# Digits of tile 1 on GpSimd, widening of tiles 1 and 2 on ScalarE, and a split last one-hot block of tile 0

**Profiler page.** The page is one execution under the profiler, slowest core; times in us unless marked ns, Lnnn a source line. Parts: engine busy times, 40 slices in busy tenths (PEclk is TensorE's granted clock), DMA queues, the critical chain, the costliest instruction groups (busy, mean ns, idle before and its releaser), DMA issues.

```text
span 140.2 us, 3418 instructions
## 1 busy us (share of the span) xinstructions
PE 133.7 (95%) x1508; PEld 107.4 (77%) x1508; DVE 112.2 (80%) x106; ACT 65.7 (47%) x142; POOL 24.4 (17%) x17
## 2 busy tenths in 40 slices
PE   5999799999899999999999999999999999999991
PEld 5899677878667887878878886788687876888870
DVE  2999999999999999799987999699969995010032
ACT  3488897671329505670538231950477053710210
POOL 2269999980000000000000000000000000000000
PEclk9999999999999999999999999999999999999999
DMA  3999992000000200010002000200020000200004
GB/s 72 369 314 319 353 369 101 0 5 0 0 0 5 96 0 5 25 71 0 0 0 96 0 0 5 91 5 0 0 91 5 0 0 5 91 0 5 0 2 181
DMA packets 7386, 9.39 MB, mean 67 GB/s; under 512 B 644, under 2 KB 6120, under 8 KB 7372
## 3 DMA queue, kind: packets, MB, share of 16 engines
q1 hardware_dynamic: 7228, 9.04, 19.6%
q10 hardware_dynamic: 144, 0.13, 0.3%
HBM read 6.61 MB, written 2.56 MB: 65 GB/s over the span
## 4 chain that ended last, share of the span: by engine, by line
PE 71%; DVE 5%; issue 0%
PE acc L380 44%; PE counts L363 14%; PE fin L412 11%; DVE hot L213 4%; PE acc L407 1%; PE counts L417 1%; DVE y L278 1%
## 5 line engine op out<-in xcount | busy, mean ns | idle before, releaser
L213 DVE TENSOR_TENSOR hot<-lows,digit_bank 100x4096 bf16<-100x4096 bf16 (+1 forms) x25 | 71.9, 2877 | 5.1 <-ACT highs L285 4.9
L380 PE MATMUL acc<-w_parts,bits 128*128 128x512 f32 x280 | 70.4, 399 | 0.0
L300 ACT ACTIVATE bits<-counts 128x440 fp32r<-128x440 f32 (+1 forms) x96 | 44.7, 546 | 53.2 <-PE counts L363 53.2
L380 PEld LDWEIGHTS acc<-w_parts,bits 128*128 128x128 f32 x280 | 50.2, 188 | 10.0 <-issue 0.4
L363 PEld LDWEIGHTS counts<-hot 100*128 100x128 bf16 x1024 | 28.7, 96 | 7.5 <-issue 5.1
L363 PE MATMUL counts<-hot 100*128 100x40 bf16 x1024 | 31.3, 180 | 0.8 <-DVE hot L213 0.6
L213 DVE TENSOR_TENSOR hot<-highs,digit_bank 100x1280 bf16<-100x1280 bf16 (+1 forms) x25 | 24.9, 998 | 0.0
L176 POOL TENSOR_TENSOR w_parts<-w_place,w_parts 128x1024 fp32r<-128x1024 f32 x10 | 23.5, 2393 | 5.9 <-ACT w_parts L292 5.9
L412 PE MATMUL fin<-w_s,hT 128*128 128x512 f32 (+1 forms) x56 | 16.4, 432 | 0.0
L225 DVE TENSOR_TENSOR h<-acc,h_high 128x256 f32<-128x256 f32 x8 | 3.3, 418 | 14.2 <-ACT h_high L309 14.2
L412 PEld LDWEIGHTS fin<-w_s,hT 128*128 128x128 f32 x56 | 9.3, 190 | 6.4 <-issue 5.8
(11 more groups left out here) (28 smaller groups left out, 24.4 us busy)
## 6 DMA issues: line engine op xcount, KB each, us to landing
w_place<-w SPq DMA_DIRECT2D x10, 512.0 KB, 9.8
out<-y SPq DMA_DIRECT2D x7, 312.5 KB, 2.5
w_s<-w SPq DMA_DIRECT2D x1, 625.0 KB, 8.3
ids_i<-ids SPq DMA_DIRECT2D x1, 350.0 KB
b_s<-b SPq DMA_DIRECT2D x1, 312.5 KB, 7.6
out<-y ACTq DMA_DIRECT2D x1, 128.0 KB, 2.2
out<-y SPq DMA_DIRECT2D x1, 128.0 KB, 2.1
out<-y SPq DMA_DIRECT2D x1, 56.5 KB, 2.2
```

The lines of the kernel that those rows point to most:

```text
L213: last = nc.vector.tensor_tensor(hot[:, lo:hi, at:at + width].rearrange("m b (v w) -> m b v w", w=2), digits[:, rows, :].unsqueeze(2).broa ...
L300: nc.scalar.activation(bits[:, t % 2, :, lo:hi], counts[:, step % COUNT_SLOTS, 0:(hi - lo) * HI].rearrange("p (b k) -> p k b", k=HI), ACT. ...
L380: last = nc.tensor.matmul(acc[:, half * BANK:(half + 1) * BANK], bits[:, half, k, :], w_parts[:, k].rearrange("p x d -> p (x d)"), start=( ...
```

**Old kernel.**

- time, median of 3: 141.91 us (141.85 to 142.06)
- profiled execution, its time / its span: 141.98 us / 140.2 us
- TensorE products, busy: 133.7 us (95%)
- VectorE, busy: 112.2 us (80%)
- ScalarE, busy: 65.7 us (47%)
- GpSimd, busy: 24.4 us (17%)
- granted TensorE clock, all slices: 9 tenths or more
- ScalarE, one chunk's high part (L292), mean: 1069 ns
- GpSimd, one chunk's low part (L176), mean: 2393 ns

**Computes.**

```python
bipr = jnp.zeros((b, n + 1), jnp.float32)              # b = 1024, n = 5000
bipr = bipr.at[jnp.arange(b)[:, None], x].set(1.0)     # x: 1024 x 100 ids
bipr = bipr[:, :-1]
h = bipr @ W1.T + b1                                   # W1: 256 x 5000
return h @ W2.T + b2                                   # W2: 625 x 256
```

**Change tried.** GpSimd computes tile 1's digits in six f32 steps (ScalarE first copies the ids to f32; the rounding constant gives the high digit), before its first `split_low`. ScalarE widens tiles 1 and 2; VectorE cuts only tile 2, between the second and third one-hot block of tile 1. Tile 0's last one-hot block is made in two, of 22 and of 10 rows, and `count` waits for blocks step by step. The first ids transfer brings two tiles. ScalarE's and TensorE's order of chunks and bursts is altered.

```diff
-FIRST_BLOCKS = [(0, 32), (32, 64), (64, 96), (96, 128)]
+FIRST_BLOCKS = [(0, 32), (32, 64), (64, 96), (96, 118), (118, 128)]
...
-        pieces = [(0, TILE), (TILE, BATCH)]
+        pieces = [(0, 2 * TILE), (2 * TILE, BATCH)]
...
             pool.wait_ge(lows_first, 1)
+            pool.wait_ge(g_widened, 1)
+            nc.gpsimd.tensor_scalar(g_shift[:, :], g_x[:, :], 0.0, float(N_IDS + 1), ALU.is_lt, ALU.mult).then_inc(g_chain, 1)
+            pool.wait_ge(g_chain, 1)
+            nc.gpsimd.tensor_tensor(g_id[:, :], g_x[:, :], g_shift[:, :], ALU.add).then_inc(g_chain, 1)
+            pool.wait_ge(g_chain, 2)
+            nc.gpsimd.tensor_scalar(g_part[:, :], g_id[:, :], (LO - 1) / 2, 1 / LO, ALU.subtract, ALU.mult)\
+                .then_inc(g_chain, 1)
+            pool.wait_ge(g_chain, 3)
+            nc.gpsimd.tensor_scalar(g_high[:, :], g_part[:, :], ROUND, ROUND, ALU.add, ALU.subtract).then_inc(g_chain, 1)
+            pool.wait_ge(g_chain, 4)
+            nc.gpsimd.tensor_scalar(g_whole[:, :], g_high[:, :], float(LO), None, ALU.mult).then_inc(g_chain, 1)
+            pool.wait_ge(g_chain, 5)
+            nc.gpsimd.tensor_tensor(g_low[:, :], g_id[:, :], g_whole[:, :], ALU.subtract).then_inc(g_digits, 1)
             for c in range(CHUNKS):
                 split_low(c)
...
+            one_hot(1, 0)
+            one_hot(1, 1)
             dve.wait_ge(ids_landed[1], 16)
-            for t in range(1, 3):
-
-                cut(t, wrap_psum, id_psum, low_psum, id_psum)
-                dve.wait_ge(vec_chain, 3 * t + 3)
-                widen(nc.vector.tensor_copy, lows, low_psum, t).then_inc(lows_first, 1)
-                dve.wait_ge(digits_int, t + 1)
-                widen(nc.vector.tensor_copy, highs, id_psum, t).then_inc(highs_first, 1)
-                dve.wait_ge(lows_first, t + 1)
-                dve.wait_ge(highs_first, t + 1)
-                if t == 1:
-                    for n in range(len(BLOCKS)):
-                        one_hot(1, n)
+            cut_past_gpsimd(2)
+            one_hot(1, 2)
...
+            act.wait_ge(ids_landed[0], 16)
+            nc.scalar.activation(g_x[:, :], ids_i[:, rows_of(1)], ACT.Copy).then_inc(g_widened, 1)
             widen_tile(0)
             split_high(0)
+            split_high(1)
+            widen_tile(1)
             burst_to_bits(0, 0)
-            split_high(1)
             split_high(2)
             burst_to_bits(0, 1)
             split_high(3)
             burst_to_bits(0, 2)
+            burst_to_bits(0, 3)
             split_high(4)
-            burst_to_bits(0, 3)
-            for c in range(5, CHUNKS):
+            for c in range(5, CHUNKS - 1):
                 split_high(c)
-            for burst in range(BURSTS):
-                burst_to_bits(1, burst)
+            burst_to_bits(1, 0)
+            split_high(CHUNKS - 1)
+            burst_to_bits(1, 1)
+            widen_tile(2)
+            burst_to_bits(1, 2)
+            burst_to_bits(1, 3)
...
             def count(t, burst):
-                pe.wait_ge(hot_ready, blocks_until(t, burst * 32 + 31))
+                made = 0
                 for step in range(burst * COUNT_SLOTS, (burst + 1) * COUNT_SLOTS):
+                    if blocks_until(t, STEPS[step][1] - 1) > made:
+                        made = blocks_until(t, STEPS[step][1] - 1)
+                        pe.wait_ge(hot_ready, made)
...
-            for c in range(6):
+            for c in range(5):
                 first_tile(c)
             count(1, 0)
             first_tile(9)
             count(1, 1)
+            first_tile(5)
+            count(1, 2)
             first_tile(6)
-            count(1, 2)
             first_tile(7)
             count(1, 3)
             first_tile(8, last_one=True)
```

More of the change, by code:

```diff
@@ L9 @@
 HI = -(-N_IDS // LO)
+ROUND = 1.5 * 2 ** 23
 TILE = 128
@@ L69, in recommender @@
         digit = sb("digit", [P, LO], bf16)
+        g_x = sb("g_x", [IDS, TILE], f32)
+        g_shift = sb("g_shift", [IDS, TILE], f32)
+        g_id = sb("g_id", [IDS, TILE], f32)
+        g_part = sb("g_part", [IDS, TILE], f32)
+        g_high = sb("g_high", [IDS, TILE], f32)
+        g_whole = sb("g_whole", [IDS, TILE], f32)
+        g_low = sb("g_low", [IDS, TILE], f32)
         hot = sb("hot", [IDS, TILE, LO + HI], bf16)
@@ L92, in recommender @@
         id_psum = digit_bank[0:IDS, 2 * TILE:3 * TILE].bitcast(i32)
-        low_psum = digit_bank[0:IDS, 3 * TILE:4 * TILE].bitcast(i32)
         acc = ctx.enter_context(nc.psum_tensor("acc", [TILE, 2 * BANK], f32))
@@ L106, in recommender @@
         digits_int = sem("digits_int")
+        g_widened = sem("g_widened")
+        g_chain = sem("g_chain")
+        g_digits = sem("g_digits")
         lows_first = sem("lows_first")
@@ L189, in cut @@
                 x = ids_i[:, rows_of(t)]
-                if t > 0:
-                    dve.wait_ge(digits_int, t)
+                cuts = t if t == 0 else t - 1
+                if cuts > 0:
+                    dve.wait_ge(digits_int, cuts)
                 nc.vector.tensor_scalar(wrap, x, 0.0, float(N_IDS + 1), ALU.is_lt, ALU.mult).then_inc(vec_chain, 1)
-                dve.wait_ge(vec_chain, 3 * t + 1)
+                dve.wait_ge(vec_chain, 3 * cuts + 1)
                 nc.vector.tensor_tensor(x_new, x, wrap, ALU.add).then_inc(vec_chain, 1)
-                dve.wait_ge(vec_chain, 3 * t + 2)
+                dve.wait_ge(vec_chain, 3 * cuts + 2)
                 nc.vector.tensor_scalar(low, x_new, LO - 1, None, ALU.bitwise_and).then_inc(vec_chain, 1)
@@ L204, in one_hot @@
                 if t > 0:
-                    if n == 0 and t > 2:
-                        dve.wait_ge(digits_ready, t - 2)
+                    if n == 0:
+                        dve.wait_ge(digits_ready, t)
                     dve.wait_ge(counted, (t - 1) * COUNT_STEPS + hi // 32 * COUNT_SLOTS)
@@ L283, in widen_tile @@
             def widen_tile(t):
-                act.wait_ge(digits_int, t + 1)
                 copy = lambda to, ints: nc.scalar.activation(to, ints, ACT.Copy)
+                if t == 1:
+                    act.wait_ge(g_digits, 1)
+                    widen(copy, lows, g_low[:, :], t)
+                    widen(copy, highs, g_high[:, :], t).then_inc(digits_ready, 1)
+                    return
+                act.wait_ge(digits_int, max(t, 1))
                 if t > 0:
```

**After the run.** The edit hardly moved the run time (-0.38%).

The changed kernel takes 141.41 us (median; 141.22 to 141.68) against 142.00 us for the kernel before in the same comparison: ratio 0.9962, 95% interval 0.9953 to 0.9971. It is faster by 0.59 us by the medians, 0.54 us by the ratio (0.0038 x 142.0; 0.41 to 0.67 by its interval). The profiled execution took 141.30 us, its span is 139.5 us, and the granted clock is 1.0 as before.

The account below looks back on a forecast made before the run. From 36.90 us on TensorE was taken to bound the kernel without a gap, so earlier arrival there pays one for one. Gains of 0.57 + 0.24 less 0.1 make 0.7 us: 141.2 us predicted, range 140.85 to 141.7.

Parts of the forecast that it names:

- the wait for tile 2's block: TensorE has room for tile 2's counts at 36.31 us, VectorE's block comes at 36.85 us; some 0.57 us, going wholly.
- the split of tile 0's last block: With 22 rows early, tile 0's counting starts right behind the warm-up products; about 0.24 us gained and no more.
- the first ids transfer, made twice as large: At the kernel's start, the ids land later; an estimated 0.1 us lost.
- the sum: Over the whole kernel, 0.57 + 0.24 - 0.1 = 0.7 us gained.
- GpSimd's six steps: Tile 1's digits before GpSimd's first subtraction: an estimated 0.3 to 0.4 us each, done near 6.2 us.
- chunk 8 of the weights: GpSimd ends this chunk near 30.2 us, TensorE wants it at 30.3 us: tight, but it fits.
- The way to slower: GpSimd's steps take about 1 us each, ScalarE waits until 10 us, tile 0's bits slip 1 us: 142.3 us; slower 0.07.

Follow-up runs that it names:

- the kernel with seven widenings from PSUM: The changed kernel with seven dead widenings, read from PSUM, on VectorE ahead of tile 2's first one-hot block: 142.09 us, ratio 0.9996 to the kernel before.

**Why the prediction was right, and which term was mis-sized.**

The main cause: once tile 0's bits are there TensorE works without a gap to the last output pieces, but for one wait of any size, for tile 2's first one-hot block from VectorE. The change takes 2.2 us of work off VectorE, the block comes 1.8 us before it is wanted, and the wait of 0.56 us goes (5.21 us from the 20 products of tile 1 to tile 2's counts before, 4.65 us after). Holding VectorE up by 2.41 us of dead work right ahead of that block, in the changed kernel, brought the wait back and the time to 142.09 us, ratio 0.9996 to the kernel before; 1.41 us of dead work left it at 141.47 us. From 36 us on both kernels run alike, so what is won by then is won at the end: tile 2's counts start 0.67 us earlier (36.23 us, before 36.90), and so do the last tile's 32 products behind the last counts (121.33 us, before 122.00).

Point by point:

- That the wait for tile 2's block costs 0.57 us (0.59 us by the pitch of the products that it was worked out from) and goes wholly, with the block ready near 34.3 us: it was 0.56 us, and the block was ready near 34.4 us.
- That the split of tile 0's last block earns 0.24 us and no more, since the warm-up products in front of the counts set the start: the trace says 0.24 us (14.79 us from the first use of the ids to the first-layer products, 15.03 us with the block whole), and in the changed kernel the chain of waits runs through the warm-up products there. With the block made whole again the kernel took 141.54 us, ratio 0.9970 (0.9958 to 0.9983) against 0.9962 (0.9953 to 0.9971): the times are too wide apart to show it.
- That the first ids transfer, made twice as large, costs 0.1 us: this is the term that was mis-sized. No row or run stood behind the 0.1 us. In the kernel before, with that one line changed, VectorE started at 2.92 us in place of 2.67 us, everything behind it slid by 0.24 to 0.25 us, and the time rose to 142.20 us, ratio 1.0022. In the seven executions traced with the doubled transfer the first use lay between 2.77 and 3.00 us, with 2.92 us in the middle; of the kernel before one execution was traced, and the timed cost, 0.31 us (0.20 to 0.44), bears the trace out. It takes back what the split earned. That tile 0's products start at the very same 17.71 us in the two traces compared is chance: over the five kernels traced with the split they start between 17.56 and 17.78 us.
- That the sum is 0.7 us: with the measured terms it is 0.56 + 0.24 - 0.25 = 0.55 us, and another 0.11 us came between 17.71 us and the 20 products, which the prediction did not have. Of that 0.09 us is TensorE's weight load for tile 1's first counts: it stood 0.35 us with the one-hot block as the releaser, now 0.26 us with none. Together 0.66 us, within the 0.41 to 0.67 us of the timed ratio, at its upper edge; the medians say 0.59 us. That the sum came so near was in part luck: this 0.11 us, which was not forecast, made up for most of the 0.15 us that the transfer cost beyond the 0.1 us. The 141.2 us of the prediction were 0.2 us too low, of which 0.09 us is the kernel before itself, 142.00 us in this comparison and 141.91 us when the prediction was made.
- That GpSimd's six steps take 0.3 to 0.4 us each and end near 6.2 us, worked out as an eighth of its 1024-wide subtraction: they took 0.45 to 0.66 us and ended at 8.07 us. These short GpSimd instructions are not the long one scaled down. It cost nothing on the way to tile 0's products: ScalarE had its second chunk done at 7.99 us and came to widen the digits at 8.10 us, and from the first use of the ids to those products it takes 14.78 us with GpSimd's steps left out, 14.79 us with them. Nor did it later, because GpSimd's fifth subtraction waits until 18.68 us for ScalarE in any case.
- That GpSimd ends chunk 8 of the weights, the last that tile 0 takes, just before TensorE wants it: it did not quite. The products of chunk 8 follow the counts before them by 0.95 us (30.54 - 29.59), before by 0.82 us. The 0.12 us was hidden: the next products wait for the bits of tile 1's last counts anyway, and start 1.04 us after chunk 8's in place of 1.16 us.
- The way to slower, ScalarE held up by slow GpSimd digits, did not come about, as the digits took 3.8 us in all (4.23 to 8.07 us). What makes the change slower is to leave GpSimd's part out: with VectorE cutting tile 1 again and TensorE's new order kept, the kernel took 142.74 us, with a wait of 1.25 us for tile 1's first block.

**What to carry to other kernels.**

Where an engine that is not the bottleneck delivers late at one point, moving work off it pays the wait of the bottleneck at that point and no more: here the block came 2.4 us earlier (34.4 us, before 36.8), which bought 0.56 us, and 1.8 us are spare. With 1.41 us of dead work put back on VectorE the time stayed where it was. Taking the widening of tile 2 alone off VectorE, 0.83 us of the kernel before, might thus have removed that wait by itself; this was not run. A transfer that stands at the head of a chain without slack is paid in full, so look for what is put into it besides the first tile's data: the split of the last block earned 0.24 us, the doubled transfer cost 0.25 us, and neither shows in the total of the change. And before more work is put on VectorE beside a busy GpSimd, look at where its operands lie: the same dead widening took 4.33 us with its input in SBUF and 0.42 us with its input in PSUM.

**What the runs showed of the hardware.**

A widening on VectorE with input and output in SBUF took 4.33 us when it began while GpSimd subtracted in SBUF, until 0.14 us after GpSimd's last subtraction; the six alike behind it, with GpSimd idle, took some 0.28 us each. One such widening was traced; the six timed executions of that kernel took 146.32 to 147.79 us. It was held through the rest of one GpSimd instruction (27.90 to 30.33 us) and the whole of the next (30.24 to 32.70 us), and did not get in between them. The same widening with its input in PSUM took 0.42 us while GpSimd worked, and the one-hot compares, which read one operand from PSUM, took 2.28 to 2.29 us for 32 rows with GpSimd at work or idle.

The Trainium skill, "SBUF — State Buffer", section "Who interferes with whom", says that VectorE's copies and casts in a two-port mode and GpSimd exclude each other, that the first to issue keeps the shared pair of ports for its whole instruction, and that the other is fully blocked. The trace agrees with a block, as the widening ended only when GpSimd had; it shows the block lasting over two GpSimd instructions that stood back to back, 4.33 us where one of them lasts 2.4 us. That the widening ran in a two-port mode, no row shows.

After TensorE had stood for 3.63 us, its clock was granted at 0.50, the 1.2 GHz level, from 39.8 us until past 45 us; seven products of 512 columns that span 1.87 us in the changed kernel spanned 3.34 us there. A wait of 0.5 us, in the kernel with seven widenings from PSUM, left the granted clock at 1.0.
